# Four graph layers on one core: how layer 3's edge products are summed into nodes

## The chip, the core and the metric

The kernel runs on one core of a Trainium2 chip, in one launch. The metric is the device time of one execution in microseconds (us), the median of the timed runs. The engines are PE (TensorE, matrix products into PSUM; PEld is its loading of the stationary operand), DVE (VectorE), ACT (ScalarE), POOL (GpSimd, which here only issues the gathers) and SP (SyncE, which issues the other DMAs).

## What is computed

There are 12500 nodes with 32 features and 212500 edges. Four message layers follow each other, each behind a layer norm; x becomes x plus the layer's result. The change lies in the fourth one, layer 3:

```python
R = jax.nn.relu(abs_distances[:, None] @ w1 + b1) @ w2 + b2      # 64 hidden values, 384 weights an edge
Y = spherical_harmonics(rel_vec)                                 # degrees 0, 1 and 2 of the direction
Fj = features[src]                                               # 8 scalars and 8 vectors of an edge's source
...
acc = acc + _NORM[i] * jnp.einsum('euv,ef,evi,ofi->euo', Rb[..., k], Yf, Fb, C)
...
out = out.at[dst].add(msg)                                       # 8 scalars and 8 vectors of the edge's target
```

For each edge every output channel u is a sum over input channels v of a weight R[u, v] times a feature that was turned by the edge's direction. There are 16 such v (8 scalar and 8 vector features), 8 scalar outputs and 8 outputs with three components, so 32 outputs an edge, each a sum of 16 products. The edges are sorted by target, and the messages are summed into their target nodes.

## The kernel before

A *unit* is 512 edges: four tiles (j = 0 to 3) of 128 edges, one edge a partition. Layer 3 runs 416 units in a loop whose body holds four. Because the edges are sorted, a unit's targets lie within 64 consecutive nodes (`narrow`, the branch that runs here; `W` is 64). The *one-hots* `oh` say for each edge which of the 64 nodes is its target; they lie in the storage of `h_nm`, and a row of the profile names them so.

Each engine runs its own stream, and the order in it is written by hand: `staged` takes a list of (step, lag) and issues for unit u each step on unit u minus its lag. `wait_units` is a wait for another engine's (or an own) semaphore of an earlier unit. What each engine does for a unit:

- **POOL** gathers the source rows, four gathers, into a ring of four units (`rows`).
- **ACT** spreads the gathered rows into `f_d`, `f_x` and `r` (L1830 to L1832), makes the hidden layer `hid` (L1822) and the one-hots (L1841, L1846).
- **PE, `weights`** (L1865): four products of 384 columns, `hid` against `w2m`, into the PSUM banks 0 to 3. Tile j waits until the products of the unit before have read its bank (`prods`). A product in fp32 is two instructions, so this step is eight of them.
- **DVE, `products`**: from PSUM times features, `ab_prod` (L1922, two tiles at a time) and `c_prod` (L1926, one tile). `ab_prod` has 16 outputs with 16 terms: rows 0 to 7 are the scalar outputs ("a"), rows 8 to 15 ("b") are multiplied by the direction later. `c_prod` has 16 terms of the 24 vector components.
- **DVE, sums of terms**: `halve` (L1935) and `quarter` (L1946) fold `c_prod` from 16 terms to 4, into `msg`; `sum_b` (L1941) adds the b terms and `direct` (L1952) multiplies the sum by the direction into `msg`'s last 24 columns. `msg` has 120 columns.
- **DVE, features**: `f_by_r` (L1896), `cross` (L1903, L1905) and `dot` (L1910).
- **PE, `window_sums`** (L488): the products are the stationary operand and the one-hots (64 columns) the moving one: four products with `ab_prod`'s a part (128 columns stationary), four with `msg` (120). Out come [128 x 64] and [120 x 64], terms still apart, in partitions.
- **DVE, `add`** (L1967): both are added into the accumulators `acc` and `big` at the unit's first node.

PE's order is `weights` of u, `window_sums` of u-1. DVE's is `halve` u-1, `f_by_r` u, `sum_b` u-1, `cross` u, `quarter` u-1, `dot` u, `direct` u-1, `products` u, `add` u-2. After the loop `sum_to_nodes` multiplies each 128 nodes of `acc` and `big` by `fold_a` and `fold_c` (L446), which adds the remaining terms and turns the sums to node-major, and adds them to `x_nm` (L1734). Ahead of the loop DVE normalises the directions (L1763 to L1767) and clears `acc` (L1768), while POOL clears `big` (L1772).

Of the kernel before, what the change touches and what calls it, by code (L numbers as in the profile page):

```python
# [28 lines left out]
ALU = mybir.AluOpType  # L29
ACT = mybir.ActivationFunctionType  # L30
AX_X = mybir.AxisListType.X

P = 128
# [23 lines left out]
MSG = 120  # L57
# [70 lines left out]
def build(nc, A, out):  # L128
    with ExitStack() as ctx:
# [50 lines left out]
        fold_a = sb("fold_a", [P, D])  # L180
        fold_c = sb("fold_c", [MSG, D])
# [37 lines left out]
        with ExitStack() as own, nc.Block() as block:  # L219
# [96 lines left out]
            def _(v):  # L316
# [6 lines left out]
                step(v.tensor_reduce(fold_a[:, 0:8], ident[:].rearrange("p (u v) -> p u v", u=8), AX_X, ALU.add))  # L323
                step(v.memset(fold_a[:, 8:D], 0.0))
                step(v.tensor_reduce(fold_c[:, 8:D], ident[0:MSG, 0:MSG].rearrange("p (q c) -> p c q", q=5), AX_X, ALU.add))
                step(v.memset(fold_c[:, 0:8], 0.0))
# [41 lines left out]
                c = w2m[0:65, 256:384].rearrange("p (v u) -> p u v", u=8)  # L368
                q = float(np.sqrt(3.0 / 32.0))
                for dst, src, s in ((ab[:, 0, :, 0:8], w4[0], 0.25), (ab[:, 0, :, 8:16], w4[1], 0.25),  # L370
                                    (ab[:, 1, :, 0:8], w4[2], q),
                                    (ab[:, 1, :, 8:16], w5[:, :, :, 2], 0.375),
                                    (c[:, :, 0:8], w5[:, :, :, 0], float(1.0 / np.sqrt(32.0))),
                                    (c[:, :, 8:16], w5[:, :, :, 1], float(np.sqrt(3.0) / 8.0))):
                    step(v.tensor_scalar(dst, src, s, None, ALU.mult))

                step(v.scalar_tensor_tensor(out=c[:, :, 0:8], in0=ab[:, 1, :, 8:16], scalar=-1.0 / 3.0,
# [1370 lines left out]
        acc_a, acc_c = acc, big  # L1748
        with ExitStack() as own:
            n2, root = acc[:, 0:NT], acc[:, NT:2 * NT]  # L1750
            sq = acc[:, 2 * NT:5 * NT].rearrange("p (t k) -> p t k", k=3)
            loaded, step_done, summed, rooted = sem("rel_loaded"), sem("rel_step"), sem("rel_summed"), sem("rel_rooted")
            with nc.Block() as block:
# [6 lines left out]
                def _(v):  # L1760
# [18 lines left out]
        with ExitStack() as own:  # L1779
# [8 lines left out]
            f_x = local(own, "f_x", [P, 2, TJ, 16, 3])  # L1788
            one = local(own, "one", [P, 1])
            f_r = local(own, "f_r", [P, TJ, 8, 9])  # L1790
            ab_prod = local(own, "ab_prod", [P, 2, TJ, 16, 16])
            c_prod = local(own, "c_prod", [P, TJ, 16, 24])
            c_half = local(own, "c_half", [P, TJ, 8, 24])
            b_sum = local(own, "b_sum", [P, TJ, 8])
            msg = local(own, "msg", [P, 2, TJ, MSG])
            idx_in, dist_in, gathered = sems("idx_in"), sems("dist_in"), sems("gathered", BU)
            (spread, hid_done, r_done, f_r_done, x_step, x_done, dot_done, hots, prods, halved, quartered, b_summed,
             away_done, msg_done, summed, added, set_up) = [sem(s) for s in (
                 "spread", "hid_done", "r_done", "f_r_done", "x_step", "x_done", "dot_done", "hots", "prods", "halved",
                 "quartered", "b_summed", "away_done", "msg_done", "summed", "added", "set_up")]  # L1800
            with nc.Block() as block:
# [11 lines left out]
                @block.gpsimd  # L1813
                def _(pool):
                    gather_loop(pool, h_table, lambda u, j: rows[:, u, j, :], idx, idx_in, gathered, spread)

                @block.scalar
                def _(a):
# [6 lines left out]
                    def spreads(i, u):  # L1825
# [5 lines left out]
                        a.copy(f_x[:, u % 2, :, 0:8, :], rows[:, u, :, 8:32].rearrange("p j (v o) -> p j v o", o=3))  # L1831
                        a.copy(r[:, u % 2], r3[:, bass.ds((i * BU + u) * TJ, TJ), :]).then_inc(spread, 1)  # L1832

                    def program(narrow):
                        width = W if narrow else P

                        def hot(i, u):
# [7 lines left out]
                            wait_units(a, summed, i, u, 2)  # L1845
# [8 lines left out]
                def _(pe):  # L1854
                    pe.wait_ge(set_up, 3)

                    def program(narrow):
                        def weights(i, u):
# [9 lines left out]
                        def window_sums(i, u):  # L1868
                            wait_units(pe, hots, i, u)
                            wait_units(pe, msg_done, i, u)  # L1870
                            wait_units(pe, quartered, i, u)
                            wait_units(pe, added, i, u, 2, 2 * adds(narrow))
# [10 lines left out]
                def _(v):  # L1883
# [4 lines left out]
                    v.memset(hid[64:65, :, :], 1.0).then_inc(set_up, 1)  # L1888

                    def program(narrow):  # L1890
                        def f_by_r(i, u):
# [5 lines left out]
                                            f_x[:, u % 2, :, 0:8, :].rearrange("p j v o -> p j (v o)").unsqueeze(3).broadcast_to([P, TJ, 24, 3]),  # L1897
                                            r[:, u % 2].unsqueeze(2).broadcast_to([P, TJ, 24, 3]), ALU.mult).then_inc(f_r_done, 1)

                        def cross(i, u):  # L1900
                            wait_units(v, f_r_done, i, u)
                            wait_units(v, prods, i, u, 2, TJ)
                            v.tensor_tensor(f_x[:, u % 2, :, 8:16, 0:2], f_r[:, :, :, 7:1:-5], f_r[:, :, :, 5:7],  # L1903
                                            ALU.subtract).then_inc(x_step, 1)
                            v.tensor_tensor(f_x[:, u % 2, :, 8:16, 2:3], f_r[:, :, :, 3:4], f_r[:, :, :, 1:2],  # L1905
# [6 lines left out]
                        def products(i, u):  # L1912
# [3 lines left out]
                            wait_units(v, halved, i, u, 1)  # L1916
# [111 lines left out]
```

## Time and profile before

| | us |
|---|---|
| time, median of 3 runs | 10115.98 (10113.9 to 10117.27) |
| the profiled execution, its time | 10100.2 |
| its span, first to last instruction | 10098.4 |
| layer 3's loop, first `weights` to last `add` | 7297.0 to 9998.6 |
| the same for each of the 416 units | 6.49 |
| `sum_to_nodes` behind it, to its last addition | 10002.1 to 10086.6 |
| PE, DVE, POOL, ACT busy in the span | 8366.4, 7297.1, 6774.5, 2126.9 |
| PE, DVE, POOL, ACT busy in 400 us of layer 3 (8200 to 8600) | 325.7, 393.0, 278.6, 166.3 |

All times below are those of one profiled execution. A *pitch* here is the time from the start of one instruction to the start of the next: instructions of one engine overlap, so a pitch is shorter than the duration that a row shows. A row of several instructions of one kind (x8) shows the time from the first's start to the last's end; the pitch is that time less one duration, divided by one less than the count.

### The profile page before, as it was taken

The page shows a single profiled execution, that of the slowest core. Times are in us where ns is not written, and L with a number is a line of the kernel's source. Part 1 is how long each engine was busy: PE and PEld are TensorE (multiplying, and loading weights), DVE is VectorE, ACT ScalarE, POOL GpSimd, SP SyncE. Part 2 cuts the span into 40 slices and gives each one's busy share as a digit, 9 for nine tenths or more (in the row PEclk, how much of TensorE's full clock was granted, in tenths as well). Part 3 has the DMA queues.
Part 4 walks back from the last instruction along what each step waited for, and adds up shares of the span by engine and source line. Part 5 has one row for each costly group of instructions (what it writes and reads, how often), then busy time and mean ns, then how long its engine had stood idle before and what let it go on. Part 6 is the DMA issues. An engine that isn't in the chain of part 4 may idle for free. (4 is left out here: it accounts for less than half of the span.)

```text
span 10098.4 us, 185167 instructions
## 1 busy us (share of the span) xinstructions
PE 8366.4 (83%) x44721; PEld 4569.6 (45%) x44721; DVE 7297.1 (72%) x16727; ACT 2126.9 (21%) x5635; POOL 6774.5 (67%) x6446
## 2 busy tenths in 40 slices
PE   5888888886999999869999997666588888888888
PEld 3333333333444444534444444554155555555556
DVE  4666666666666666555555556887699999999996
ACT  1222222220000000001111110000244444444442
POOL 2777777774777777547777775775176666676663
PEclk9888888887999999879999999998688888888887
DMA  3222222223222222223333333221111111111111
GB/s 79 67 67 67 66 68 67 67 67 38 42 41 41 41 41 40 29 49 70 68 72 69 70 70 64 73 73 50 21 32 31 31 31 31 31 31 31 31 31 22
DMA packets 680821, 506.54 MB, mean 50 GB/s; under 512 B 376556, under 2 KB 519213, under 8 KB 680622
## 3 DMA queue, kind: packets, MB, share of 16 engines
q1 hardware_dynamic: 457710, 404.30, 15.0%
q0 software_dynamic: 192512, 99.64, 7.7%
q10 hardware_dynamic: 30528, 1.74, 0.2%
q8 instruction: 33, 0.54, 0.0%
q14 instruction: 38, 0.31, 0.0%
HBM read 436.89 MB, written 68.10 MB: 50 GB/s over the span
## 5 line engine op out<-in xcount | busy, mean ns | idle before, releaser
L515 POOL DMA_INDIRECT rows<-h_table,idx x3328 | 3492.1, 1049 | 1467.2 <-issue 895.1
L1322 POOL DMA_INDIRECT rows<-h_table,idx x1344 | 1353.2, 1007 | 634.3 <-issue 403.2
L953 POOL DMA_INDIRECT rows<-h_table,idx x1344 | 1382.3, 1029 | 508.9 <-issue 392.0
L1338 PE MATMUL banks<-big 128*128 128x512 bf16 x6300 | 1418.0, 380 | 74.3 <-DVE chosen L1452 55.8
L1865 PE MATMUL banks<-w2m,hid 128*128 128x384 f32 x3328 | 1385.3, 568 | 93.3 <-ACT hid L1822 91.0
L975 PE MATMUL banks<-big 128*128 128x512 bf16 x6300 | 1420.3, 380 | 0.0
L1338 PEld LDWEIGHTS banks<-big 128*128 128x128 bf16 x6300 | 603.2, 98 | 878.5 <-issue 213.6
L1865 PEld LDWEIGHTS banks<-w2m,hid 128*128 128x128 f32 x3328 | 712.8, 225 | 536.4 <-issue 191.4
L975 PEld LDWEIGHTS banks<-big 128*128 128x128 bf16 x6300 | 597.8, 99 | 689.3 <-issue 4.2
L488 PE MATMUL banks<-h_nm,ab_prod 128*128 128x64 f32 x3328 | 480.4, 290 | 509.8 <-DVE msg L1952 506.7
L806 DVE TENSOR_TENSOR_SCAN run<-keep,run,banks 32x512 f32<-32x512 f32 x415 | 525.5, 1266 | 490.3 <-PE banks L721 489.8
L1146 DVE SCALAR_TENSOR_TENSOR z<-zc 128x512 f32<-128x512 f32 x376 | 370.4, 985 | 702.1 <-ACT zc L1396 702.1
L1926 DVE TENSOR_TENSOR c_prod<-banks,f_x 128x384 f32<-128x384 f32 x1664 | 841.9, 547 | 0.0
L488 PEld LDWEIGHTS banks<-h_nm,ab_prod 128*128 128x128 f32 x3328 | 431.5, 201 | 748.2 <-issue 733.4
L1036 DVE TENSOR_SCALAR big<-code_row,group_code 128x512 bf16<-128x512 int16 x2100 | 627.9, 364 | 115.3 <-DMA code_row<-codes_dram 114.8
L1444 DVE TENSOR_SCALAR big<-code_row,group_code 128x512 bf16<-128x512 int16 x2100 | 647.1, 376 | 0.0
L1922 DVE TENSOR_TENSOR ab_prod<-banks,f_d 128x512 f32<-128x512 f32 x832 | 571.1, 686 | 48.9 <-PE banks L1865 2.7
L709 PE MATMUL banks<-feat,wzb 128*64 128x512 f32 x832 | 549.3, 748 | 7.4 <-DVE feat L789 3.3
L697 PE MATMUL banks<-ident,rows 128*32 128x128 f32 x1664 | 291.8, 305 | 304.6 <-DMA rows<-h_table,idx 303.7
L721 PE MATMUL banks<-hid,w2x 65*32 65x512 f32 x832 | 513.0, 703 | 0.0
L488 PE MATMUL banks<-h_nm,msg 128*120 128x64 f32 x3328 | 470.7, 290 | 0.0
L763 ACT ACTIVATE hid<-banks,cols 64x512 f32<-64x512 f32 x416 | 283.9, 682 | 885.0 <-PE banks L709 885.0
(256 smaller groups left out, 11756.8 us busy)
## 6 DMA issues: line engine op xcount, KB each, us to landing
rows<-h_table,idx POOLq DMA_INDIRECT x6016, 2.4
dst_b<-in_dst_row SPq DMA_DIRECT2D x416, 128.0 KB
z<-z_dram SPq DMA_DIRECT2D x416, 128.0 KB, 2.6
dist<-in_dist SPq DMA_DIRECT2D x416, 128.0 KB
feat<-in_eaT SPq DMA_DIRECT2D x752, 64.0 KB
z_dram<-z SPq DMA_DIRECT2D x336, 128.0 KB, 2.3
keep<-keep_dram SPq DMA_DIRECT2D x416, 64.0 KB
by_edge<-in_eaT SPq DMA_DIRECT2D x416, 64.0 KB
```

The lines of the kernel that those rows point to most:

```text
L488: last = pe.matmul(o, piece, hot[:, j, 0:W] if narrow else hot[:, j, :], start=(k == 0 and (j == 0 or not narrow)), stop=(k == len(pieces) ...
L515: pool.indirect_dma_start(out=rows_of(u, j), out_offset=None, in_=table, in_offset=bass.IndirectOffsetOnAxis(ap=idx[:, u // 2, (u % 2) * T ...
L709: last = pe.matmul(ps[2][0:64, :], wzb[:, u % 2, :], feat[:, u % 2, :], start=True, stop=True)
L953: pool.indirect_dma_start(out=rows[:, u, j, :], out_offset=None, in_=h1_table, in_offset=bass.IndirectOffsetOnAxis(ap=idx[:, u // 2, (u % ...
L975: last = pe.matmul(ps[5][:, :], table[:, k, g * P:(g + 1) * P], masks[:, g, :], start=(g == 0 and k == 0), stop=(g == GROUPS - 1 and k == 2))
L1036: last = v.tensor_scalar(masks[:, g, :], code_row[:], group_code[:, g:g + 1], None, ALU.is_equal)
L1322: pool.indirect_dma_start(out=rows[:, u // 2, j, u % 2, :], out_offset=None, in_=h_table, in_offset=bass.IndirectOffsetOnAxis(ap=idx[:, u ...
L1338: last = pe.matmul(ps[4][:, :], table[:, k, g * P:(g + 1) * P], masks[:, g, :], start=(g == 0 and k == 0), stop=(g == GROUPS - 1 and k == 2))
L1444: last = v.tensor_scalar(masks[:, g, :], code_row[:], group_code[:, g:g + 1], None, ALU.is_equal)
L1865: pe.matmul(ps[j][:, 0:384], hid[:, u % 2, j * P:(j + 1) * P], w2m[:], start=True, stop=True).then_inc(r_done, 1)
L1922: v.tensor_tensor(ab_prod[:, u % 2, j:j + 2], banks[:, j:j + 2, 0:256].rearrange("p j (a v) -> p j a v", v=16), f_d[:, u % 2, j:j + 2, :]. ...
L1926: v.tensor_tensor(c_prod[:, j].rearrange("p v (u o) -> p v u o", o=3), ps[j][:, 256:384].rearrange("p (v u) -> p v u", u=8).unsqueeze(3).b ...
```

## The change

The products stay where they are, but are laid out as 640 columns a tile in `big`: 128 b columns, 128 a columns, 384 of c, with the 16 terms innermost everywhere (the order of the columns of `w2m` and of `f_x` follows). In `window_sums` the operands change places: the one-hots are stationary (64 columns) and 512 columns of products, a and c, move. The even tiles write PSUM partitions 0 to 63, the odd ones 64 to 127 of one bank. `msg` has 24 columns, b times the direction, and is added by a small product into the column of term 0 of each vector component. `halve` and `quarter` go. DVE sums the 16 terms once for a unit, out of PSUM, into `node_out` [128 x 32] (`reduce`); PE adds the two halves and turns the result to [32 x 64] with `halves` (`fold_outputs`); DVE adds it to `acc`. `f_by_r` reads the gathered rows itself, so POOL waits for it too before it overwrites them.

```diff
-                            window_products(pe, ps[4 + u % 2], P,
-                                            lambda j: [ab_prod[:, u % 2, j, 0:8, :].rearrange("p u v -> p (u v)")],
-                                            oh[:, u % 2], narrow)
-                            window_products(pe, ps[6 + u % 2], MSG, lambda j: [msg[:, u % 2, j, :]], oh[:, u % 2],
-                                            narrow).then_inc(summed, 1)
-                        unit, drain = staged(((weights, 0), (window_sums, 1)))
+                            hot, cut = oh[:, u % 2], prod[:, u % 2]
+                            if narrow:
+                                wait_units(pe, reduced, i, u, 2)
+                                for j in range(TJ):
+                                    o = ps[4 + u % 2][j % 2 * W:(j % 2 + 1) * W, :]
+                                    direct = o[:, P:512].rearrange("p (c v) -> p c v", v=16)[:, :, 0]
+                                    if j < 2:
+                                        pe.matmul(o, hot[:, j, 0:W], cut[:, j, 128:640], start=True, stop=False)
+                                    last = pe.matmul(direct, hot[:, j, 0:W], msg[:, u % 2, j, :], start=False, stop=False)
+                                    if j >= 2:
+                                        last = pe.matmul(o, hot[:, j, 0:W], cut[:, j, 128:640], start=False, stop=True)
+                                last.then_inc(summed, 1)
+                                return
...
+                        def fold_outputs(i, u, j=0):
...
+                            pe.wait_ge(reduced, n + 1)
...
+                            pe.matmul(ps[6 + k][0:D, 0:W if narrow else P], node_out[:, k, :],
+                                      halves[:] if narrow else ident[:], start=True, stop=True).then_inc(folded, 1)
+                        if narrow:
+                            unit, drain = staged(((weights, 0), (window_sums, 1), (fold_outputs, 2)))
...
-                        def halve(i, u):
...
-                        def quarter(i, u):
...
+                        def reduce(i, u, j):
...
+                            v.wait_ge(summed, n + 1)
...
+                            v.tensor_reduce(node_out[:, k, :], ps[4 + k][:, :].rearrange("p (c v) -> p c v", v=16), AX_X,
+                                            ALU.add).then_inc(reduced, 1)
+
+                        def add(i, u, j):
...
+                            v.wait_ge(folded, n + 1)
...
+                            w = acc[0:D, bass.ds(n0, W if narrow else P)]
+                            v.tensor_tensor(w, w, ps[6 + k][0:D, 0:W if narrow else P], ALU.add).then_inc(added, 1)
...
-                        unit, drain = staged(((halve, 1), (f_by_r, 0), (sum_b, 1), (cross, 0), (quarter, 1), (dot, 0),
-                                              (direct, 1), (products, 0), (add, 2)))
+                            unit, drain = staged(((sum_b, 1), (f_by_r, 0), (direct, 1), (cross, 0), (dot, 0),
+                                                  (lambda i, u: reduce(i, u, 0), 2), (lambda i, u: add(i, u, 0), 3),
+                                                  (products, 0)))
...
-                    step(v.memset(acc_a[:], 0.0))
...
-                    pool.memset(acc_c[:], 0.0)
+                    pool.memset(acc[0:D, :], 0.0)
...
-        sum_to_nodes(((acc_a[:, :], fold_a[:]), (acc_c[0:MSG, :], fold_c[:])), D, add_to_x)
+        sum_to_nodes(((acc[0:D, :], None),), D, add_to_x)
```

On PE, one unit of the loop before, `weights` of one unit and then `window_sums` of the unit before it (sizes are those of the output, 64 or 384 columns; a row stands for one product, or so many):

```order
L1865 MATMUL banks<-w2m,hid 128x384
L1864 REGISTER_ALU
L1865 MATMUL banks<-w2m,hid 128x384
L1864 REGISTER_ALU
L1865 MATMUL banks<-w2m,hid 128x384 x2
L101 ISA
L488 MATMUL banks<-h_nm,ab_prod 128x64 x4
L488 MATMUL banks<-h_nm,msg 120x64 x4
```

And the same place now, up to the fold:

```order
L1870 MATMUL banks<-w2m,hid 128x384 x2
L100 ISA
L100 REGISTER_ALU
L1883 MATMUL banks<-big,h_nm 64x512
L1884 MATMUL banks<-msg,h_nm 64x24
L1883 MATMUL banks<-big,h_nm 64x512
L1884 MATMUL banks<-msg,h_nm 64x24 x2
L1886 MATMUL banks<-big,h_nm 64x512
L1884 MATMUL banks<-msg,h_nm 64x24
L1886 MATMUL banks<-big,h_nm 64x512
L1901 REGISTER_ALU
L1903 REGISTER_ALU
L1904 MATMUL banks<-halves,node_out 32x64
```

Eight products of 64 columns became four of 512, four of 24 and one of 64. The large product of tile 0 and its small one write the lower half, those of tile 1 the upper one; in tiles 2 and 3 the small product stands first.

On DVE, one unit before, from its last products on (one of those written out ahead of the loop, in the loop's order):

```order
L1926 TENSOR_TENSOR c_prod<-banks,f_x 128x384 x2
L1961 TENSOR_LOAD first
L1961 ISA x2
L1967 ISA
L1967 TENSOR_TENSOR acc<-acc,banks 128x64
L1967 REGISTER_ALU
L1967 TENSOR_TENSOR big<-big,banks 120x64
L1935 TENSOR_TENSOR c_half<-c_prod 128x768
L1896 TENSOR_TENSOR f_r<-f_x,r 128x288
L1941 TENSOR_REDUCE b_sum<-ab_prod 128x32
L1903 TENSOR_TENSOR f_x<-f_r 128x4x8x2
L1905 TENSOR_TENSOR f_x<-f_r 128x4x8
```

And now:

```order
L1961 TENSOR_TENSOR big<-banks,f_x 128x384 x2
L1970 TENSOR_REDUCE b_sum<-big 128x32
L1930 TENSOR_TENSOR f_r<-rows,r 128x288
L1977 TENSOR_TENSOR msg<-b_sum,r 128x96
L1938 TENSOR_TENSOR f_x<-f_r 128x4x8x2
L1940 TENSOR_TENSOR f_x<-f_r 128x4x8
L1945 TENSOR_REDUCE f_d<-f_r 128x4x8
L1994 TENSOR_REDUCE node_out<-banks 128x32
L2000 TENSOR_LOAD first
L2000 ISA x2
L2005 ISA
L2005 TENSOR_TENSOR acc<-acc,banks 32x64
```

The sum of the b terms now follows the last product directly, the sum out of PSUM and one addition stand between `dot` and the next `products`, and the addition is that of a unit three back.

## Rows read from the trace of the kernel before

**Rows 1.** Windows: stretch, busy time of each engine, granted PE clock, DMA

```profile
core 0: us, PE busy (x) PEld busy (x) DVE busy (x) ACT busy (x) POOL busy (x), PEclk, DMA share, GB/s
3300.00:3700.00 400.00, 380.87 (x2306) 191.99 (x2304) 253.07 (x765) 5.06 (x19) 308.78 (x300) 1.00 0.22 41
8200.00:8600.00 400.00, 325.69 (x1491) 223.66 (x1490) 393.03 (x991) 166.33 (x560) 278.56 (x248) 0.89 0.14 31
```

**Rows 2.** Waits in 7700 to 10098: engine, waited for, total us, times, longest

```profile
PE banks L488 <- DVE msg L1952: 434.9, 318, 2.4
```

**Rows 3.** Timeline, DVE, one unit of layer 3: start, us, what, idle before

```profile
8514.40 0.69 DVE L1922 TENSOR_TENSOR ab_prod<-banks,f_d 128x512 f32<-128x512 f32 x1
8515.01 1.01 DVE L1926 TENSOR_TENSOR c_prod<-banks,f_x 128x384 f32<-128x384 f32 x2
8515.94 0.68 DVE L1922 TENSOR_TENSOR ab_prod<-banks,f_d 128x512 f32<-128x512 f32 x1
...
8517.47 0.21 DVE L1967 TENSOR_TENSOR acc<-acc,banks 128x64 f32 x1
8517.59 0.21 DVE L1967 TENSOR_TENSOR big<-big,banks 120x64 f32 x1
8517.72 0.95 DVE L1935 TENSOR_TENSOR c_half<-c_prod 128x768 f32<-128x768 f32 x1
8518.59 0.45 DVE L1896 TENSOR_TENSOR f_r<-f_x,r 128x288 f32<-128x288 f32 x1
8518.96 0.68 DVE L1941 TENSOR_REDUCE b_sum<-ab_prod 128x32 f32<-128x512 f32 x1
8519.56 0.25 DVE L1903 TENSOR_TENSOR f_x<-f_r 128x64 f32<-128x64 f32 x1
...
8519.84 0.56 DVE L1946 TENSOR_TENSOR msg<-c_half 128x384 f32<-128x384 f32 x1
8520.31 0.28 DVE L1910 TENSOR_REDUCE f_d<-f_r 128x32 f32<-128x96 f32 x1
...
8520.87 0.69 DVE L1922 TENSOR_TENSOR ab_prod<-banks,f_d 128x512 f32<-128x512 f32 x1
```

**Rows 4.** Timeline, PE, the same unit

```profile
8514.49 1.10 PE L488 MATMUL banks<-h_nm,ab_prod 128*128 128x64 f32 x8 [0.75 <-DVE msg L1952]
8515.42 1.00 PE L488 MATMUL banks<-h_nm,msg 128*120 128x64 f32 x8
8516.26 2.80 PE L1865 MATMUL banks<-w2m,hid 128*128 128x384 f32 x8
```

**Rows 5.** Timeline, PE, layer 2: a product of 512 fp32 columns, full clock

```profile
4600.89 1.02 PE L1358 MATMUL banks<-feat,w_pair 128*128 128x512 f32 x2
4601.75 4.70 PE L1338 MATMUL banks<-big 128*128 128x512 bf16 x21
```

**Rows 6.** Timeline, PE, layer 2: products with 64 stationary columns, then 128

```profile
6620.58 1.14 PE L488 MATMUL banks<-oh,z 128*64 128x64 f32 x16 [1.36 <-DVE acc L502]
6621.65 1.16 PE L1547 MATMUL banks<-w2d,z 128*128 128x128 f32 x8
```

**Rows 7.** Timeline, PE, layer 0: 32, 64, then 128 stationary columns

```profile
1502.94 1.07 PE L709 MATMUL banks<-feat,wzb 128*64 128x512 f32 x2
1503.95 0.36 PE L744 MATMUL banks<-sb__37,sh 128*128 128x98 bf16 x4
```

**Rows 8.** Sums to nodes: L446's line, and the timeline behind layer 2

```profile
L446 PE MATMUL banks<-fold_a,acc x196: 393/401/401, 10002.2 to 10085.1; 128*128 128x32 f32 x196
7196.50 9.56 PE L444 MATMUL banks<-ident,acc 32*128 32x32 f32 x98 [1.01 <-PEq L1699]
```

**Rows 9.** Timeline ahead of layer 3's loop: the two clearings and the directions

```profile
7240.57 10.66 POOL L1772 MEMSET big<- 128x12672 f32 x1 [242.66 <-POOLq L421]
7273.00 5.41 DVE L1767 TENSOR_TENSOR by_edge<-by_edge,acc 128x5040 f32<-128x5040 f32 x1
7281.12 10.62 DVE L1768 MEMSET acc<- 128x12672 f32 x1 [2.71 <-issue]
```

More of the change, by code:

```diff
@@ new lines, in window_sums @@
+                            for j in range(TJ):
+                                n = (i * BU + u) * TJ + j
+                                if not (isinstance(n, int) and n < 2):
+                                    pe.wait_ge(reduced, n - 1)
+                                pe.matmul(ps[4 + j % 2][:, :], hot[:, j, :], cut[:, j, 128:640],
+                                          start=True, stop=True).then_inc(summed, 1)
+                                fold_outputs(i, u, j)
+                        def fold_outputs(i, u, j=0):
+                            n = (i * BU + u) * rounds + j
+                            k = (u if narrow else j) % 2
+                            pe.wait_ge(reduced, n + 1)
+                            if not (isinstance(n, int) and n < 2):
+                                pe.wait_ge(added, n - 1)
+                            pe.matmul(ps[6 + k][0:D, 0:W if narrow else P], node_out[:, k, :],
+                                      halves[:] if narrow else ident[:], start=True, stop=True).then_inc(folded, 1)
@@ L1879, in program @@
+                        if narrow:
+                            unit, drain = staged(((weights, 0), (window_sums, 1), (fold_outputs, 2)))
+                        else:
+                            unit, drain = staged(((weights, 0), (window_sums, 1)))
                         flow(pe, unit, tail=drain)
@@ L1888, in _ @@
                     v.memset(hid[64:65, :, :], 1.0).then_inc(set_up, 1)
+                    v.tensor_tensor(halves[:], ident[:, 0:W], ident[:, W:2 * W], ALU.add).then_inc(set_up, 1)
                     def program(narrow):
+                        rounds = adds(narrow)
                         def f_by_r(i, u):
@@ L1929, in products, with sum_b @@
                                                 ALU.mult).then_inc(prods, 1)
[L1931 removed]
+                        def sum_b(i, u):
                             wait_units(v, prods, i, u, 0, TJ)
[L1934 to L1938 removed]
@@ L1957, in add @@
-                        def add(i, u):
-                            wait_units(v, summed, i, u)
-                            for j in range(adds(narrow)):
-                                t = (i * BU + u) * TJ + j
-                                n0 = v.value_load(first[0:1, bass.ds(t, 1)], min_val=0, max_val=N)
-                                if not (isinstance(t, int) and t == 0):
-                                    v.wait_ge(added, 2 * (i * BU + u if narrow else t))
-                                c = slice(0, W) if narrow else slice(j * P, (j + 1) * P)
-                                for sums, bank, height in ((acc_a, ps[4 + u % 2], P), (acc_c, ps[6 + u % 2], MSG)):
-                                    w = sums[0:height, bass.ds(n0, W if narrow else P)]
-                                    v.tensor_tensor(w, w, bank[0:height, c], ALU.add).then_inc(added, 1)
@@ new lines, in all_rounds @@
+                        def all_rounds(i, u):
+                            for j in range(rounds):
+                                reduce(i, u, j)
+                                add(i, u, j)
+                        if narrow:
+                            unit, drain = staged(((sum_b, 1), (f_by_r, 0), (direct, 1), (cross, 0), (dot, 0),
+                                                  (lambda i, u: reduce(i, u, 0), 2), (lambda i, u: add(i, u, 0), 3),
+                                                  (products, 0)))
+                        else:
+                            unit, drain = staged(((sum_b, 1), (direct, 1), (f_by_r, 0), (cross, 0), (dot, 0), (all_rounds, 1),
+                                                  (products, 0)))
```

114 lines of the change are left out of this document (63 added, 51 removed).

## The prediction

> **What bounds the kernel now.** I read the windows first. In 400 us of layer 3 [rows 1] DVE is busy for 393.0 us, PE for 325.7, POOL for 278.6: DVE has no gap, PE has. The waits say the same: PE stands 434.9 us before `window_sums` for DVE's last step, `direct` [rows 2]. Then the timeline of one unit: DVE's period is 6.47 us, from 8514.40 to 8520.87 [rows 3], while PE's work for a unit goes from 8514.49 to about 8518.9 [rows 4], 4.4 us at the full clock; it then idles for 2 us. So each 0.1 us that DVE loses in a unit is worth 42 us (416 units), until PE or POOL is late. PE's reserve is those 2 us and no more, and the change gives PE much more to do. So the question is not what DVE saves but which engine ends last afterwards.
>
> **DVE's part.** Its instructions overlap by their tails, so I count pitches, not durations [rows 3]. Gone are `halve` (8517.72 to 8518.59, 0.87), `quarter` (8519.84 to 8520.31, 0.47) and one of two additions (0.12): 1.46 us. Added is the sum of 512 elements out of PSUM. The sum of 512 in SBUF has a pitch of 0.60 (8518.96 to 8519.56), the product of 512 out of PSUM 0.61 (8514.40 to 8515.01), so 0.6. `sum_b` now waits for the end of the last product, which stood behind two additions before: two `c_prod` take 1.01 us to their end and 0.93 to the next start, so about 0.1 with the semaphore. The waits ahead of `products` stood behind `direct` and now stand behind the addition, as short an operation, and cost the same. The strides change, not the element counts. DVE's new floor is 6.47 - 1.46 + 0.6 + 0.1, or 5.7 to 5.8 us a unit. POOL's stays below: 248 gathers took 278.6 us [rows 1], 1.12 us each, with about 0.3 between them 5.7 us for four. The new wait of POOL for `f_by_r` lies four units back, where the ring of `rows` holds it back already, and costs nothing. ACT is busy for 166 of 400 us and gains no step.
>
> **PE's part**, for a unit at the full clock:
> - `weights` stays: eight instructions of 384 columns, 2.80 us to the last one's end [rows 4]. Two instructions of 512 fp32 columns have a pitch of 0.43 us (4600.89 to 4601.75) [rows 5], so 384 columns have 0.32 to 0.33; eight make 2.65.
> - The large products: four of 512 columns are eight instructions at 0.43, 3.44 us. The old `window_sums` cost 1.77 (8514.49 to 8516.26) [rows 4] and is gone.
> - The small products: eight instructions of 24 columns. The nearest row has 16 of 64 columns with 64 stationary ones in 1.07 us, with a change of width behind them [rows 6]: about 0.06 each. Upper bound 0.49, lower bound nothing, if they run beside a large product of the other half; I take 0.05 each, 0.40, nearer to the row.
> - The fold: two instructions of 64 columns at 0.06, 0.12.
> - Changes of stationary width, 128 to 64 to 32 to 128 columns, three a unit; there was none. Sixteen at 0.06 leave 0.1 us to the next width [rows 6], two of 512 columns at 0.43 leave 0.15 of 1.01 [rows 7]. I take 0.12 each, 0.36; bounds 0.2 and 0.45.
>
> One behind the other these make 2.65 + 3.44 + 0.40 + 0.12 + 0.36 = 6.97 us, above the old period of 6.49 (2701.6 us for 416 units) and far above DVE's new floor. **PE becomes the bound**, unless the two column halves of the array work at once. No row shows two products on different halves, so the gain from that is bounded by nothing and by half of the large and small products, 1.9 us. Where in between? The order on PE says what could run together, if an instruction starts in its turn and only its own half must be free: tile 0's small product stands behind its large one on the same half, and tile 1's large one behind that, so these follow each other; so do tile 1's small one and tile 2's. Only at the end does a product of the upper half (tile 3) stand directly behind a large one of the lower (tile 2). Tile 2's second instruction of 0.43 us then runs beside tile 3's small product and first large instruction: 0.43 us saved, and about 0.05 where small ones meet. That gives 6.97 - 0.48 = 6.49 us a unit.
>
> The Trainium skill, "TensorE: Matmul & The Clock Gate", Part 3, says that matrix products start and end in program order while those of different tiles overlap; by it the period would be those 6.49 us. Its page "TensorEngine Tiling (Array Packing)", Theoretical Speedup, promises up to twice the speed for 64 columns, which is the rival "both halves" below, and no row here shows either. The same page's Key Properties say that a change of the tiling mode drains the engine; that agrees with the 0.10 and 0.15 us of [rows 6, 7].
>
> Does the loop reach PE's own time? PE's order is `weights` u, `window_sums` u-1, fold u-2. Counted from the start of `weights` u, DVE has two tiles of weights after 1.5 us and its products (3.1 us) end at 4.6; `direct` of u follows 1.3 us later, at 5.9, and PE asks for it only in the next unit, at 6.5 + 2.7. The sum of u-2 begins when `window_sums` u-2 is done, before `weights` u starts, and is ready 5 us ahead of the fold. So PE waits for nothing, and the clock should stay up: at 380.9 of 400 us busy the granted clock was 1.00, at 325.7 it was 0.89 [rows 1].
>
> **Outside the loop.** `sum_to_nodes` went from 10002.2 to 10086.6 with four instructions for 128 nodes; now one transpose, as behind layer 2, where all 98 took 9.56 us from 7196.5 on [rows 8], 10.2 with the last addition: 84.4 becomes 10.2, 74 us less, wholly on the path. DVE's clearing goes: from the end of the directions (7278.4) to its end (7291.7) are 13.3 us [rows 9], of which 2.7 of idle time may stay: 12. POOL's clearing of 32 partitions takes at most the 10.66 of the 128 and ends at 7251, hidden behind DVE's directions; were it late it would cost under 11. The last units' sum, fold and addition in a row cost some 2. Together -84 us. So the loop may lose up to 84 / 416 = 0.20 us a unit, to 6.70, before the kernel is slower.
>
> **The sum.** The profiled execution took 10100.2 us, 16 less than the median of the runs, so I add 16: 10116 - 84 + 416 x (6.49 - 6.49) = about 10030 us. The bounds of the small products, of the widths and of what overlaps give 6.30 to 6.65 us a unit, 9950 to 10100.
>
> **The rivals.**
> - *One after the other* (the other side). The halves don't overlap, whatever the order: 6.97 us a unit, bounds 6.75 and 7.15. 10032 + 416 x 0.48 = 10230 us (10140 to 10305). It decides from a period of 6.70 on. For it: every PE row in the trace is one instruction behind the other.
> - *Both halves.* The small product queued for one half does not hold up the other half's: large and small products shrink from 3.84 to 1.92, PE needs 5.1 us, and DVE with 5.75 is the bound again, POOL with 5.7 beside it. At 5.8 us a unit 10032 - 416 x 0.69 = 9743 us; to 6.1 where a stretch of low clock makes PE late, 9870.
> - *Slow halves.* In the narrow mode loading the one-hots is not hidden behind the running product, or the clock stays at 0.89. Eight loads at 0.1 make 7.8 us a unit, 6.97 / 0.89 also 7.8: about 10575 us. Against it: a product with 64 stationary columns has the pitch of its columns alone [rows 7], so its load was hidden.
>
> The Trainium skill, "TensorE: Matmul & The Clock Gate", Part 3, says that loads overlap running products only where the row group differs, which speaks for slow halves; [rows 7] speak against it.
>
> **How the numbers follow.** One overlapped piece 0.35, one after the other 0.28, both halves 0.25, slow halves 0.12. What a measurement of this kernel can tell from no change is about 0.2%, 20 us, or a period of 6.65 to 6.75. Faster are both halves and all but 0.02 of the first: 0.58. Within 0.2% fall that 0.02 and the lower end of one after the other: 0.08. Slower 0.34. The range takes in both halves and one after the other up to 7.04 us a unit: 9740 to 10260. It leaves out slow halves and 0.06 of the others.
>
> **What would show it.** In the profile after, PE in layer 3 busy without gaps at a clock of 1.00, DVE waiting at the reduction for PE or ahead of the first product for `weights`, a period near 6.5 us, and the start of tile 3's first large instruction less than 0.2 us behind that of tile 2's second. Starts 0.43 us apart throughout mean one after the other. DVE without gaps at 5.8 us means both halves. The sum to nodes must take 10 us instead of 84. I am wrong if small instructions cost well over 0.06 us, if a change of width costs over 0.15, or if the order doesn't keep tile 1 behind tile 0.

## The result, and the profile after

The changed kernel takes 9690.4 us (median of 4 runs, 9686.8 to 9692.3) against 10114.9 before (4 runs): 424.5 us less, a ratio of 0.958 with a 95% interval of 0.9563 to 0.9596. The forecast was 10030 us in a range of 9740 to 10260; the time lies 50 us below the range. The rival "both halves" had named 9743.

The profiled execution took 9692.3 us, its span is 9690.5. In the trace, 407.9 us go as follows.

| part | before | after | less |
|---|---|---|---|
| ahead of the loop, to the first `weights` | 7297.0 | 7286.6 | 10.4 |
| loop, to the last addition | 2701.6 | 2377.8 | 323.8 |
| from there to the first product of `sum_to_nodes` | 3.5 | 3.1 | 0.4 |
| `sum_to_nodes` to its last addition | 84.5 | 11.3 | 73.2 |

The profile of before had been 15 us short of its median, that of after is 2 us above its own; that is the rest of the 424.5.

The loop's share is 0.778 us for each of 416 units: the period fell from 6.494 to 5.716 us. First the windows after, the same columns as in [rows 1]:

```profile
8200.00:8600.00 400.00, 381.30 (x1826) 161.32 (x1825) 392.01 (x984) 190.86 (x630) 265.76 (x282) 1.00 0.16 35
```

PE is busy for 381 us instead of 326, and DVE for 392.0, as before. Both look full. PE's granted clock is 1.00 in the whole stretch, the upper of its two levels (2.4 GHz), where it was 0.89 before, a mean of stretches at the upper and at the lower one (1.2 GHz). What PE does for a unit is in its timeline, which answers to [rows 4]:

```profile
8504.12 1.08 PE L1883 MATMUL banks<-big,h_nm 128*64 128x512 f32 x4 [0.21 <-issue]
8505.00 0.40 PE L1884 MATMUL banks<-msg,h_nm 128*64 128x24 f32 x8
8505.20 1.09 PE L1886 MATMUL banks<-big,h_nm 128*64 128x512 f32 x4
8506.23 0.30 PE L1904 MATMUL banks<-halves,node_out 128*32 128x64 f32 x2
8506.54 3.08 PE L1870 MATMUL banks<-w2m,hid 128*128 128x384 f32 x8
8509.83 1.08 PE L1883 MATMUL banks<-big,h_nm 128*64 128x512 f32 x4 [0.21 <-issue]
```

L1883 is the large products of tiles 0 and 1, four instructions. They are through in 1.08 us from the first start to the last end, where two alone took 1.02 [rows 5]. `window_sums` takes 2.11 us (8504.12 to 8506.23), not the 3.5 of the forecast, in which 0.48 had been taken off for overlap. The timeline in two narrower stretches shows the start of the second one. The first row is the stretch from 8504.00 to 8504.13, the second the one from 8504.00 to 8504.14:

```profile
8504.12 0.61 PE L1883 MATMUL banks<-big,h_nm 128*64 128x512 f32 x1 [0.21 <-issue]
8504.12 0.66 PE L1883 MATMUL banks<-big,h_nm 128*64 128x512 f32 x2 [0.21 <-issue]
```

The second instruction is there from 8504.14 on, so it began 0.01 to 0.02 us behind the first; in all units between 7500 and 9500 us it is 0.013. On one half the pitch is 0.43 or more, so this is the other half: tile 1's large product starts although tile 0's second instruction and both of its small product stand ahead of it on PE and wait. In the same units tile 3's large product (L1886) starts 0.03 to 0.04 us behind tile 2's.

`weights` (L1870) now lasts 3.08 us, 0.28 more than in [rows 4], and the waits say for whom (7500 to 9500, 352 units; engine, waited for, total, times, longest):

```profile
ACT f_d L1833 <- DVE msg L1977: 1024.2, 352, 3.1
...
PEld banks L1870 <- DVE big L1961: 299.8, 968, 0.6
...
PE banks L1883 <- DVE msg L1977: 37.8, 88, 0.4
```

PE waits for the products that must have left their bank (0.85 us a unit over its weight loads, some of it beside running work). DVE's timeline, which answers to [rows 3]:

```profile
8505.33 0.69 DVE L1957 TENSOR_TENSOR big<-banks,f_d 128x512 f32<-128x512 f32 x1
8505.93 1.01 DVE L1961 TENSOR_TENSOR big<-banks,f_x 128x384 f32<-128x384 f32 x2
8506.86 0.68 DVE L1957 TENSOR_TENSOR big<-banks,f_d 128x512 f32<-128x512 f32 x1
8507.46 1.01 DVE L1961 TENSOR_TENSOR big<-banks,f_x 128x384 f32<-128x384 f32 x2
8508.50 0.69 DVE L1970 TENSOR_REDUCE b_sum<-big 128x32 f32<-128x512 f32 x1
8509.11 0.45 DVE L1930 TENSOR_TENSOR f_r<-rows,r 128x288 f32<-128x288 f32 x1
...
8510.13 0.68 DVE L1994 TENSOR_REDUCE node_out<-banks 128x32 f32<-128x512 f32 x1
8510.73 0.20 DVE L2005 TENSOR_TENSOR acc<-acc,banks 32x64 f32 x1
8510.91 0.69 DVE L1957 TENSOR_TENSOR big<-banks,f_d 128x512 f32<-128x512 f32 x1
```

The new sum has a pitch of 0.60 us, as costed. One gap is there that the old order had not: behind the last product, 1.04 us from the start of the last pair to `sum_b` instead of 0.93 (over the units from 7500 to 9500 us, 1.07 on average). Another has moved. Ahead of `products` the short operation was `direct` before, and it is the addition now. The line ahead of the last one of [rows 3]:

```profile
8520.50 0.25 DVE L1952 TENSOR_TENSOR msg<-b_sum,r 128x96 f32<-128x96 f32 x1
```

From there to `products` (8520.87) it was 0.37 us. From the addition's start it is 0.18 us here (8510.73 to 8510.91), 0.30 in the unit before (8505.03 to 8505.33), and on average 0.24. Where nothing waits behind them, `direct` has a pitch of 0.17 to 0.18 and the addition one of 0.13, so the waits ahead of `products` cost about 0.19 us before and 0.11 now. The sum to nodes and then what stands ahead of the loop, for [rows 8, 9]:

```profile
9667.47 10.63 PE L437 MATMUL banks<-ident,acc 32*128 32x32 f32 x98 [3.88 <-PEq L1793]
```

```profile
7244.30 10.65 POOL L1763 MEMSET acc<- 32x12672 f32 x1 [243.51 <-POOLq L414]
7276.18 5.41 DVE L1759 TENSOR_TENSOR by_edge<-by_edge,big 128x5040 f32<-128x5040 f32 x1
7282.05 0.81 SPq L517 DMA_DIRECT2D idx<-in_src_t  x2
```

The clearing of 32 partitions takes as long as that of 128, and is hidden. From the end of the directions to the first `weights` it was 18.6 us before (7278.4 to 7297.0) and is 5.0 now (7281.6 to 7286.6), 13.6 less. The table has 10.4, since the directions ended 3.2 us later in the profiled execution after. The profile after by itself leaves two things open: whether the overlap of the halves is what the loop won, and which engine bounds it now. The experiments are about these.

### The profile page after: what moved, and what is told of

It reads as the page before. It is cut to its first block and busy times, and to the rows that moved or that the text cites. A ratio compares the mean times of both kernels' runs of the same rounds, so it can differ in the third digit from the quotient of the medians.

```text
span 9690.5 us, 184872 instructions
## 1 busy us (share of the span) xinstructions
PE 8338.6 (86%) x44922; PEld 3949.3 (41%) x45259; DVE 6950.4 (72%) x15891; ACT 2145.5 (22%) x5635; POOL 6494.0 (67%) x6446
## 5 line engine op out<-in xcount | busy, mean ns | idle before, releaser
L1814 POOL DMA_INDIRECT rows<-h_table,idx x1664 | 1573.0, 945 | 807.8 <-issue 777.3
L508 POOL DMA_INDIRECT rows<-h_table,idx x1664 | 1643.9, 988 | 604.5 <-issue 491.9
L1315 POOL DMA_INDIRECT rows<-h_table,idx x1344 | 1354.6, 1008 | 633.9 <-issue 400.7
L946 POOL DMA_INDIRECT rows<-h_table,idx x1344 | 1385.0, 1030 | 516.1 <-issue 395.0
L1331 PE MATMUL banks<-big 128*128 128x512 bf16 x6132 | 1409.2, 380 | 83.4 <-DVE chosen L1445 55.8
L968 PE MATMUL banks<-big 128*128 128x512 bf16 x6131 | 1382.5, 380 | 26.7 <-issue 25.9
L1870 PE MATMUL banks<-w2m,hid 128*128 128x384 f32 x3328 | 1274.5, 513 | 81.0 <-ACT hid L1825 76.7
L1961 DVE TENSOR_TENSOR big<-banks,f_x 128x384 f32<-128x384 f32 x1664 | 840.2, 546 | 0.0
L1870 PEld LDWEIGHTS banks<-w2m,hid 128*128 128x128 f32 x3328 | 563.8, 189 | 585.7 <-DVE big L1961 346.8
L1957 DVE TENSOR_TENSOR big<-banks,f_d 128x512 f32<-128x512 f32 x832 | 569.9, 685 | 24.1 <-PE banks L1870 0.9
L1883 PE MATMUL banks<-big,h_nm 128*64 128x512 f32 x1664 | 452.4, 613 | 112.2 <-issue 66.2
L481 PE MATMUL banks<-oh,z 128*64 128x64 f32 x3328 | 237.2, 225 | 269.0 <-DVE acc L495 264.6
```

What stands on the lines that cost most here:

```text
L508: pool.indirect_dma_start(out=rows_of(u, j), out_offset=None, in_=table, in_offset=bass.IndirectOffsetOnAxis(ap=idx[:, u // 2, (u % 2) * T ...
L946: pool.indirect_dma_start(out=rows[:, u, j, :], out_offset=None, in_=h1_table, in_offset=bass.IndirectOffsetOnAxis(ap=idx[:, u // 2, (u % ...
L968: last = pe.matmul(ps[5][:, :], table[:, k, g * P:(g + 1) * P], masks[:, g, :], start=(g == 0 and k == 0), stop=(g == GROUPS - 1 and k == 2))
L1315: pool.indirect_dma_start(out=rows[:, u // 2, j, u % 2, :], out_offset=None, in_=h_table, in_offset=bass.IndirectOffsetOnAxis(ap=idx[:, u ...
L1331: last = pe.matmul(ps[4][:, :], table[:, k, g * P:(g + 1) * P], masks[:, g, :], start=(g == 0 and k == 0), stop=(g == GROUPS - 1 and k == 2))
L1814: pool.indirect_dma_start(out=rows[:, u, j, :], out_offset=None, in_=h_table, in_offset=bass.IndirectOffsetOnAxis(ap=idx[:, u // 2, (u % 2 ...
```

## The experiments

Each is the changed kernel with one edit, but for 9 and 10, which combine some. Versions 1 to 6 were timed in one execution each, 7 to 10 in four, which lay within 3 to 32 us of each other; of the single ones only version 3 differs from the changed kernel by less than that.

**1. One half.** All tiles write partitions 0 to 63. DVE's `reduce` reads these alone, and the upper half of `node_out` is cleared once ahead of the loop (not shown here).

```diff
-                                    o = ps[4 + u % 2][j % 2 * W:(j % 2 + 1) * W, :]
+                                    o = ps[4 + u % 2][0:W, :]
...
-                                        pe.matmul(o, hot[:, j, 0:W], cut[:, j, 128:640], start=True, stop=False)
+                                        pe.matmul(o, hot[:, j, 0:W], cut[:, j, 128:640], start=(j == 0), stop=False)
```

> All four tiles' products write the lower half (partitions 0 to 63) and accumulate there; node_out's upper half is zero. Work on PE, DVE and ACT is otherwise that of the changed kernel. Theory A (the gain in the loop is that the two halves of PE work side by side): large and small products now stand one behind the other, 8 x 0.43 + 8 x 0.03 to 0.06 us instead of 2.1 us, PE needs 2.65 + 3.7 to 3.9 + 0.3 = 6.7 to 6.9 us a unit against 5.72 measured, and the kernel takes 9690 + 416 x 1.0 to 1.2 = 10100 to 10190 us. Theory B (products with moving edge products are cheaper on their own, halves don't matter): no change, 9690 us.

Measured: 10263.8 us, 573 more than the changed kernel and 149 more than the one before. Its PE timeline:

```profile
8502.34 2.85 PE L1870 MATMUL banks<-w2m,hid 128*128 128x384 f32 x8
8505.12 1.07 PE L1883 MATMUL banks<-big,h_nm 128*64 128x512 f32 x2
8506.03 0.24 PE L1884 MATMUL banks<-msg,h_nm 128*64 128x24 f32 x2
8506.11 1.05 PE L1883 MATMUL banks<-big,h_nm 128*64 128x512 f32 x2
...
8509.16 0.30 PE L1904 MATMUL banks<-halves,node_out 128*32 128x64 f32 x2
8509.39 0.91 PE L1870 MATMUL banks<-w2m,hid 128*128 128x384 f32 x2
```

Now tile 0's small product follows its large one after 0.91 us, and tile 1's large one follows that. `window_sums` takes 4.04 us (8505.12 to 8509.16), the unit 7.05 (8502.34 to 8509.39), and PE is busy 400 of 400 us. With the same work on PE the halves alone are worth 573 us: theory A, and 74 us above the upper end that it had named, whose sum of at most 6.9 us a unit was 0.15 too small. This kernel is the rival "one after the other", forecast at 6.97 us a unit and 10230 us: 7.05 and 10264.

**2. By half.** Tiles in the order 0, 2, 1, 3.

```diff
-                                for j in range(TJ):
+                                for j in (0, 2, 1, 3):
```

> The tiles are taken in the order 0, 2, 1, 3: all that writes the lower half stands ahead of all that writes the upper one. Theory A1 (each half takes its own instructions as they come, and one that waits for its half doesn't hold up the other's): the upper half's first large product starts beside the lower half's first although six instructions stand between, and the time stays at 9690 us. Theory A2 (starts keep program order, only neighbours overlap): the upper half begins behind the lower one's last start, window_sums takes about 3.4 us instead of 2.1, PE 6.4 us a unit, 9690 + 416 x 0.65 = 9960 us.

Measured: 9857.1 us, between the two. PE's timeline:

```profile
8502.78 1.07 PE L1883 MATMUL banks<-big,h_nm 128*64 128x512 f32 x2
8503.69 0.30 PE L1884 MATMUL banks<-msg,h_nm 128*64 128x24 f32 x3
8503.79 0.64 PE L1883 MATMUL banks<-big,h_nm 128*64 128x512 f32 x1
8503.84 0.22 PE L1884 MATMUL banks<-msg,h_nm 128*64 128x24 f32 x1
8503.90 0.62 PE L1886 MATMUL banks<-big,h_nm 128*64 128x512 f32 x1
...
8505.88 0.30 PE L1904 MATMUL banks<-halves,node_out 128*32 128x64 f32 x2
```

Neither theory holds in full. Tile 1's large product (8503.79) starts ahead of tile 2's (8503.90), which precedes it in the program, so program order between the halves is not kept. But it starts 1.01 us after tile 0's, when five of the eight instructions of the lower half have begun and three still wait. Those are as many as wait ahead of it in the changed kernel, where it starts at once (tile 0's second large and two small instructions). This gave a new theory: the other half is reached past three waiting instructions, not past more.

**3. Alternate.** Large 0 and 1, the four small ones, large 2 and 3.

`large(j)` issues tile j's large product into its half, `bank(j)`.

```diff
-                                for j in range(TJ):
...
+                                large(0)
+                                large(1)
+                                for j in range(TJ):
+                                    direct = bank(j)[:, P:512].rearrange("p (c v) -> p c v", v=16)[:, :, 0]
+                                    pe.matmul(direct, hot[:, j, 0:W], msg[:, u % 2, j, :], start=False, stop=False)
+                                large(2)
+                                last = large(3)
```

> Large 0, large 1, the four small products, large 2, large 3: the order in which the halves would overlap even if starts kept program order. Theory A1: nothing is left to gain, window_sums stays at 2.1 us and the time at 9690 us within 0.2%. Theory A2: window_sums becomes shorter than in the changed kernel, but DVE bounds the loop, so the time stays and only the PE rows differ.

Measured: 9694.7 us, no change; its `window_sums` took 2.10 us (8505.43 to 8507.53). The time alone can't tell here, as DVE bounds the loop (experiments 5 and 6), but the order that would have been needed if starts kept program order shortens `window_sums` by no more than 0.01 us, so nothing had been lost to order.

**4. Five in between.** Large 0, small 0, small 2, large 1, small 1, small 3, large 2, large 3.

```diff
-                                for j in range(TJ):
...
+                                for half in range(2):
+                                    large(half)
+                                    for j in (half, half + 2):
+                                        direct = bank(j)[:, P:512].rearrange("p (c v) -> p c v", v=16)[:, :, 0]
+                                        pe.matmul(direct, hot[:, j, 0:W], msg[:, u % 2, j, :], start=False, stop=False)
+                                large(2)
+                                last = large(3)
```

> window_sums in the order large 0, small 0, small 2, large 1, small 1, small 3, large 2, large 3: between the first instruction of large 0 and that of large 1 stand five instructions for the lower half, where the changed kernel has three. If the other half's instruction is reached past three waiting ones but not more, as the starts in by_half suggest (large 1 began when three were left ahead of it), large 1 begins only when small 0 has, 0.9 us after large 0: window_sums takes about 3.0 us instead of 2.1, PE 6.0 us a unit, 9690 + 416 x 0.2 to 0.3 = 9770 to 9820 us. If five are no obstacle either, 9690 us.

Measured: 9829.2 us.

```profile
8505.55 1.07 PE L1883 MATMUL banks<-big,h_nm 128*64 128x512 f32 x2
8506.45 0.19 PE L1888 MATMUL banks<-msg,h_nm 128*64 128x24 f32 x1
8506.46 0.64 PE L1883 MATMUL banks<-big,h_nm 128*64 128x512 f32 x1
8506.48 0.33 PE L1888 MATMUL banks<-msg,h_nm 128*64 128x24 f32 x3
```

Large 1 starts 0.91 us after large 0, the moment the first small instruction has begun and three of the five are left. The unit takes 6.01 us. The new theory foretold the start, and the time lies 9 us above the range that it gave. The same trace shows that four waiting instructions are too many. Large 0's second instruction (first row, a stretch inside it) leaves four ahead of large 1. When large 1's second one has begun, four stand ahead of large 2, whose half is free:

```profile
8506.03 0.59 PE L1883 MATMUL banks<-big,h_nm 128*64 128x512 f32 x1
...
8506.94 0.59 PE L1883 MATMUL banks<-big,h_nm 128*64 128x512 f32 x1
8507.37 0.19 PE L1888 MATMUL banks<-msg,h_nm 128*64 128x24 f32 x1
8507.38 0.64 PE L1883 MATMUL banks<-big,h_nm 128*64 128x512 f32 x1
```

Large 1 doesn't start at 8506.03 but 0.43 us later, when the first small instruction has begun and three are left. Large 2 doesn't start at 8506.94 but at 8507.38, again when the first small one has begun.

**5. One more large product.** Tile 1's is done twice.

```diff
+                                    if j == 1:
+                                        pe.matmul(o, hot[:, j, 0:W], cut[:, j, 128:640], start=True, stop=True)
```

> Tile 1's large product is done twice (the second replaces the first): 0.86 us more for the upper half, no other change. If PE has the reserve that its rows show (5.06 us of work in a unit of 5.72, 0.66 us free), 0.2 us a unit come out, 9690 + 85 = 9775 us. If PE already bounds the loop (PE is busy 381 of 400 us), all 0.86 us come out: 10050 us. If the second product hides altogether beside the lower half, 9690.

Measured: 9797.7 us, 107 more where 85 were expected, 0.26 us a unit for 0.86 us of work on the upper half. PE had about 0.6 us free in each unit of 5.72 and so needs 5.1, although its rows count it busy for 95% of the time: it did not bound the loop. With the added product it does: in the window from 8200 to 8600 it is busy for 400.0 us, and DVE for 374.6.

**6. The sum twice.** The first result goes into a column that is not read.

```diff
+                            v.tensor_reduce(node_out[:, 2 + k, :], ps[4 + k][:, :].rearrange("p (c v) -> p c v", v=16), AX_X,
+                                            ALU.add)
```

> DVE does the sum out of PSUM twice, the first time into a column that nobody reads: one more pitch of 0.6 us on DVE, nothing more on PE. If DVE bounds the changed loop (392 of 400 us busy, 5.70 us a unit, while PE needs 5.1): 9690 + 416 x 0.6 = 9940 us. If PE bounds it (381 of 400 us busy), much of the 0.6 us is hidden: under 9800 us.

Measured: 9877.3 us, 187 more, 0.45 us a unit instead of 0.60. In the same window DVE is busy for 396.3 us and PE for 357.6. DVE's timeline shows where most of the missing 0.15 went:

```profile
8504.46 0.69 DVE L1994 TENSOR_REDUCE node_out<-banks 128x32 f32<-128x512 f32 x1
8505.06 0.69 DVE L1996 TENSOR_REDUCE node_out<-banks 128x32 f32<-128x512 f32 x1
8505.66 0.20 DVE L2007 TENSOR_TENSOR acc<-acc,banks 32x64 f32 x1
8505.79 0.67 DVE L1957 TENSOR_TENSOR big<-banks,f_d 128x512 f32<-128x512 f32 x1
```

From the addition to the products it is 0.13 us here in every unit, its own pitch, where the changed kernel has 0.16 to 0.33, 0.24 on average: 0.11 of the 0.15. So DVE bounds the loop, and not by its arithmetic alone. The theory that came of it: the waits and register instructions ahead of `products` take time, which long operations ahead of them cover. That led to the next three.

**7. Reorder.** `f_by_r` ahead of `sum_b`, `cross` ahead of `direct`.

```diff
-                            unit, drain = staged(((sum_b, 1), (f_by_r, 0), (direct, 1), (cross, 0), (dot, 0),
+                            unit, drain = staged(((f_by_r, 0), (sum_b, 1), (cross, 0), (direct, 1), (dot, 0),
```

> DVE's order becomes f_by_r, sum_b, cross, direct, dot: f_by_r stands between the last product and sum_b, which reads it, and cross between sum_b and direct. If the wait for the product just issued costs DVE 0.06 to 0.1 us a unit, the kernel gains 25 to 40 us, 9650 to 9665. msg is ready about 0.6 us later for PE; if PE's reserve doesn't cover that, 9690 or more.

Measured: 9626.6 us (9623.6 to 9626.9), 64 less than the changed kernel, 0.15 us a unit, and more than the 25 to 40 us expected. The last pair of products and the next operation are 0.93 us apart again. On average over the units from 7500 to 9500 us they had been 1.07 apart, so this gap is 0.14 of the 0.15; the 0.06 to 0.1 expected had come from a single unit.

**8. Fewer waits.** Eight waits go that an earlier wait of DVE implies: two in `f_by_r`, one each in `cross`, `sum_b` and `direct`, three in `products`. (The expectation says seven.) The three:

```diff
-                            wait_units(v, x_step, i, u)
                             wait_units(v, x_done, i, u)
                             wait_units(v, dot_done, i, u)
-                            wait_units(v, b_summed, i, u, 2)
-                            wait_units(v, summed, i, u, 2, rounds)
```

> Seven waits of DVE in a unit go that an earlier wait of DVE on the same or a later event implies: three of six ahead of products, two ahead of f_by_r, one each ahead of cross, direct and sum_b is left out where implied. If waiting instructions cost DVE time of their own (0.3 us stand between the addition and products, of which the addition is 0.12), 0.03 to 0.05 us each where no long operation covers them: 0.1 to 0.15 us a unit, 9630 to 9650 us. If they are covered, 9690.

Measured: 9635.6 us (9612.6 to 9644.2), 55 less, 0.13 us a unit. From the addition to `products` it is 0.15 us on average instead of 0.24, and from the last product to `sum_b` 0.03 less: the waits are not free where a short operation precedes them.

**9. Both.** The edits of 7 and 8.

> Both edits together. If each works and they are independent: the sum of their gains, 60 to 100 us, 9590 to 9630; PE needs 5.1 us a unit, so it should not end last at 5.5.

Measured: 9569.4 us (9560.4 to 9576.8), 121 less than the changed kernel and 0.947 (0.9452 to 0.9484) of the one before: the two gains, 64 and 55, add up. That is 21 us below the range expected, which had been written down before 7 and 8 were timed. Its windows:

```profile
8200.00:8600.00 400.00, 382.15 (x1912) 175.50 (x1913) 399.99 (x1033) 199.97 (x662) 287.62 (x295) 1.00 0.18 37
```

DVE is now busy all the time, in a period of 5.43 us. This is the fastest version that was run.

**10. Addition first.** On top of 9, the addition of u-3 ahead of the sum of u-2.

```diff
-                                                  (lambda i, u: reduce(i, u, 0), 2), (lambda i, u: add(i, u, 0), 3),
+                                                  (lambda i, u: add(i, u, 0), 3), (lambda i, u: reduce(i, u, 0), 2),
```

> The kernel with both edits (9569 us), and the addition of u-3 ahead of the sum of u-2: the long sum then stands directly ahead of products and covers its waits. If the gap behind the short addition (0.13 to 0.2 us from its start to products') is in part such waits, 0 to 0.07 us a unit, 9540 to 9569; if loading the node number is now uncovered behind dot, up to 0.1 us a unit more, 9610.

Measured: 9732.4 us, 163 more than version 9, 0.39 us a unit. The sum does cover the waits of `products` (0.60 and 0.61 us from one to the other), but the addition stands still ahead of itself:

```profile
8502.32 0.26 DVE L1942 TENSOR_REDUCE f_d<-f_r 128x32 f32<-128x96 f32 x1
8502.98 0.21 DVE L1997 TENSOR_TENSOR acc<-acc,banks 32x64 f32 x1 [0.40 <-issue]
```

It needs the unit's first node in a register. Loading it behind the short `dot` is not covered, which behind the long sum it was. From `dot` to the next operation it is 0.59 us on average, where version 9 has 0.19, and that is the whole loss. The profile names no other engine for this gap; that it is the load of the register, and not another instruction of DVE's sequencer there, was not tested by itself. A loss was one of the two outcomes expected, but of 0.1 us at most, and 0.39 was measured.

## Why the prediction was wrong

- **The step that failed is how much of PE's work runs side by side.** The forecast took it that "an instruction starts in its turn and only its own half must be free", so that only tile 3's first instruction would run beside tile 2's, 0.48 us saved. In fact an instruction for the free half starts past three waiting ones of the busy half. All four tiles run in pairs: `window_sums` takes 2.11 us instead of 4.04 on one half, 1.93 saved, the upper bound that the forecast had named (1.9). The rule from the Trainium skill, "TensorE: Matmul & The Clock Gate", Part 3, that products start in program order doesn't hold between the halves here: in experiment 2 tile 1's large product starts at 8503.79, tile 2's, which precedes it, at 8503.90. The Trainium skill, "TensorEngine Tiling (Array Packing)", Theoretical Speedup, says up to twice as fast for 64 columns; 4.04 against 2.11 us is 1.9.
- **PE did not become the bound**, therefore, and the loop fell to DVE's floor. This was the rival "both halves", with a chance of 0.25. Its sum, 9743, was 53 us high and set the lower end of the range, so that the time fell outside: it took 5.8 us for the period instead of 5.716 (35 us), the upper end of a floor that the forecast itself had put at 5.7 to 5.8, and the 16 us by which before's profile fell short, which the profile after doesn't. With 5.7 the rival's sum would have been about 9700.
- **DVE's part was right in its sum**, in part by luck. The floor of 5.7 to 5.8 us a unit is the measured period of 5.716, and the new sum has the pitch of 0.60. But the wait for the last product cost 0.14 us on average instead of 0.1, and the waits ahead of `products`, said to "cost the same", cost 0.08 less than they had behind `direct`. The two errors nearly cancel.
- **PE's work was right, one behind the other.** The sum of 6.97 us a unit is 7.05 in experiment 1. The large products take 0.43 to 0.48 us an instruction there, the small ones 0.03 to 0.06. "Slow halves" (7.8 us a unit) did not occur: the clock is 1.00, and with these pitches the loads of the one-hots cost next to nothing.
- **Outside the loop**: 73 us less in `sum_to_nodes` against 74. From the directions to the loop it is 13.6 less against 12.
- **The clock** went to 1.00 as forecast, though PE has about 0.6 us free in a unit, which the forecast hadn't counted on.
- **The signs.** The forecast wanted tile 3's first large instruction less than 0.2 us behind tile 2's second, a period near 6.5 us and DVE waiting for PE. Tile 3's first stands 0.04 us behind tile 2's *first* instead, and with DVE busy for 392 of 400 us and a period of 5.7 the profile has the sign that it had named for "both halves". It had also said that it would be wrong "if the order doesn't keep tile 1 behind tile 0", and tile 1's large product starts 0.013 us behind the first instruction of tile 0's.

## What to carry to other kernels

When two engines are close, write down for each what it needs for a unit, and test which one bounds by adding work to each alone: here 0.86 us more on PE cost 0.26, 0.60 more on DVE cost 0.45, while both engines' rows read "busy". Products with at most 64 stationary columns can be spread over both column halves of PE for nearly twice the speed, provided that the first one for the other half stands close behind: with one or three instructions of the busy half waiting ahead it starts at once, with four or more it waits until three are left. On a bounding DVE, put an operation that doesn't read the last result behind it, drop waits that an earlier one implies, and keep long operations, not short ones, ahead of waits and, as far as experiment 10 shows it, register loads.

## What the runs showed of the hardware that was not expected

- PE starts an instruction for a free column half ahead of waiting ones for the busy half: 0.01 us behind the first with three waiting in between (changed kernel), 0.91 us with five, 1.01 us with seven, the latter two when three are left. With four left it did not start for 0.43 us (experiment 4).
- Waiting instructions cost DVE time behind a short operation: eight a unit fewer gave 0.13 us (9690 to 9636 us). The addition moved behind a short operation stood still for 0.3 to 0.4 us, which is put down to its register load.
- A POOL clearing of 32 partitions takes the 10.65 us of one of 128 partitions.
